# A fused attention and binary-weight layer on eight cores: the passage between its two stages rearranged

**Trace summary.** How to read it: one execution, slowest core, us unless ns; L and a number is a source line. 1 busy time by engine, 2 the same in 40 slices (tenths; PEclk the granted TensorE clock), 3 DMA queues, 4 the chain that set the end, 5 groups by cost and what they waited for, 6 DMA issues and landing times.

```text
span 1617.6 us, 31026 instructions; the slowest of 8 cores (1608.5 to 1617.6 us)
## 1 busy us (share of the span) xinstructions
PE 1406.1 (87%) x9090; PEld 809.8 (50%) x9224; DVE 1108.4 (69%) x2980; ACT 825.7 (51%) x1673; POOL 203.2 (13%) x368
## 2 busy tenths in 40 slices
PE   3669999999999999999999998225889999999994
PEld 2445665665665665665666665113334444444442
DVE  5868877777877877877877877233356666665754
ACT  4750776677776776776776776326002121212122
POOL 1000111111111211111121113001100000000000
PEclk9999999999999999999999999657899999999997
DMA  9542352452452452462462332962933424242221
GB/s 261 200 95 53 54 100 45 79 98 48 80 99 47 80 106 43 76 111 46 69 112 47 66 73 47 167 100 50 285 95 104 131 92 142 80 147 88 92 53 78
DMA packets 191267, 155.17 MB, mean 96 GB/s; under 512 B 168160, under 2 KB 176352, under 8 KB 182784
## 3 DMA queue, kind: packets, MB, share of 16 engines
q0 software_dynamic: 22656, 94.45, 25.9%
q1 hardware_dynamic: 168448, 58.73, 17.0%
HBM read 132.19 MB, written 29.36 MB: 100 GB/s over the span
## 4 chain that ended last, share of the span: by engine, by line
PE 69%; DVE 11%; issue 8%; ACT 5%; another core or an unknown queue 3%; DMA 2%; POOL 0%; ACTq 0%; DVEq 0%; SPq 0%; POOLq 0%
PE PQ L327 32%; PE PB L397 14%; PE PC L410 14%; PE PV L378 5%; PE PSA L361 4%; ACT XB L680 3%; DMA AFM<-xb 2%; DVE T L441 2%; DVE T L444 1%; DVE XB L553 1%; ACT LNXT L649 1%; DVE QN L518 1%; DVE QR L450 1%; DVE QST L457 1%
## 5 line engine op out<-in xcount | busy, mean ns | idle before, releaser
L327 PE MATMUL PQ<-WH,LNXT 128*128 128x384 bf16 x4096 | 763.0, 328 | 53.4 <-ACT LNXT L649 27.1
L327 PEld LDWEIGHTS PQ<-WH,LNXT 128*128 128x128 bf16 x4096 | 396.4, 98 | 316.3 <-issue 67.8
L680 ACT ACTIVATE XB<-PSA 128x512 bf16<-128x512 f32 (+3 forms) x640 | 330.5, 521 | 57.3 <-DVE LNC L531 45.9
L685 ACT ACTIVATE S4B<-XB 128x512 bf16<-128x512 bf16 (+3 forms) x380 | 220.7, 581 | 54.5 <-ACT XB L680 1.7
L397 PE MATMUL PB<-LNXT,AT 128*128 128x512 bf16 x994 | 224.4, 385 | 10.6 <-DVE X L582 9.0
L410 PE MATMUL PC<-SW,L2F 128*128 128x512 fp8e4 x1024 | 223.3, 379 | 0.0
L361 PE MATMUL PSA<-QFM,KFM 128*128 128x512 bf16 (+3 forms) x536 | 187.2, 355 | 6.7 <-ACT XB L680 5.3
L441 DVE TENSOR_TENSOR T<-PQ,CT 128x256 f32<-128x256 f32 x256 | 107.6, 420 | 115.9 <-PE PQ L327 114.7
L397 PEld LDWEIGHTS PB<-LNXT,AT 128*128 128x128 bf16 x1024 | 101.2, 99 | 134.4 <-issue 17.1
L735 POOL TENSOR_TENSOR S4B<-S4B,TRI 128x128 bf16<-128x128 bf16 x160 | 80.0, 501 | 697.4 <-ACT S4B L685 693.2
L410 PEld LDWEIGHTS PC<-SW,L2F 128*128 128x128 bf16 x1024 | 100.0, 98 | 121.0
(11 more groups left out here) (94 smaller groups left out, 1028.0 us busy)
## 6 DMA issues: line engine op xcount, KB each, us to landing
WH<-wqkv POOLq DMA_DIRECT2D x16, 1536.0 KB, 15.2
X<-xb POOLq DMA_DIRECT2D x16, 1024.0 KB, 5.6
out<-X POOLq DMA_DIRECT2D x16, 1024.0 KB, 4.5
XB<-fwt POOLq DMA_DIRECT2D x16, 512.0 KB, 17.3
attn_sc<-AFM SPq DMA_DIRECT2D x16, 512.0 KB, 4.9
LNXT<-wout POOLq DMA_DIRECT2D x4, 2048.0 KB, 40.4
AT<-attn_sc POOLq DMA_DIRECT2D x16, 512.0 KB, 6.2
XB<-xb SPq DMA_DIRECT2D x7, 1024.0 KB, 5.7
```

Of the source, the lines that this page charges most:

```text
L327: mm = t.matmul(PQ[m % 2][:, 0:384], LNXT[:, kc * N + m * 128:kc * N + m * 128 + 128], WH[par][:, kc * 384:(kc + 1) * 384], start=(kc == 0 ...
L680: s.activation(S2B[u % 4][:, 0:nj], PS[u % 4][:, 0:nj], ACTF.Square).then_inc(s2, 1)
L685: s.activation(S4B[u % 8][:, 0:nj], S2B[u % 4][:, 0:nj], ACTF.Square).then_inc(s4, 1)
```

**Starting point.**

- time, median of 3 executions: 1620.66 us (1620.07 to 1621.02)
- the profiled execution's own time: 1619.12 us
- span of its slowest core (core 6): 1617.6 us
- spans of the eight cores: 1608.5 to 1617.6 us
- PE matmul busy: 1406.1 us (87%)
- VectorE (DVE) busy: 1108.4 us (69%)
- ScalarE (ACT) busy: 825.7 us (51%)
- second squaring on ACT (L685), mean of one: 581 ns
- chain that ended last, by engine: PE 69%, DVE 11%, issue 8%, ACT 5%

**Reference program.**

```python
a = layernorm(x)
q, k, v = split(a @ w_qkv)                    # rope and layernorm on q and k, per head
s = tril((q @ k.T) ** 4)                      # per head
attn = (s / s.sum(-1)) @ v
x = x + layernorm(attn @ w_out)               # attn: heads side by side
alpha = mean(abs(weight), over inputs)        # one value per output
y = layernorm(x) @ (sign(weight) * alpha).T + bias
x = x + layernorm(y)
```

**Modification.**

- Every block of `LNXT` now holds 128 rows of the input (`m * E + kc * 128`), so that a block is free when its projection of the last head is done. `w_out` comes into these blocks one by one (16 loads of 128 rows): eleven during step 15, the other five after its last projection. Before, four loads of 512 columns were issued at the end of step 15.
- `fwload` of a block is issued one step (one head) earlier, at `m == 4`; so the last is issued in step 15, not 16. `fwsign` stays where it was.
- In step 16 the normalization of head 15's q and k is done by `m == 3`, its transposes are issued at `m == 3` and the gain is applied at `m == 8`.
- In the last head the vector engine takes three of four second squarings, not one of two.
- The last head is spilled in four groups of four row blocks. The first three chunks of attention rows and two of `x` are loaded for stage B as the SyncE program reaches them, into tiles that stage A no longer uses.
- `alpha` is summed in two parts within step 17, in the projection's PSUM banks, and written over the cosine table.
- The wait for the end of stage A is dropped for the tensor engine, and comes later in the vector and scalar programs.

```diff
 def squared_by_vector(h, u):
-    return h >= H - 2 and u % 2 == 1
+    return u % 4 != 0 if h == H - 1 else h == H - 2 and u % 2 == 1
...
+                if j == 4 * i + 3 and (h == H - 1 or i == NB - 1):
+                    yield 0.0, ("spill", h, i, 0)
             done += 1
-    yield 0.0, ("spill", h, 0, 0)
...
-                while normed < min(MC, (m + 1) * 16 / 13):
+                while normed < min(MC, (m + 1) * (16 / 13 if p < H else 4)):
...
-                if m == 12:
+                if m == (12 if p < H else 3):
                     yield ("final", p - 1, 0, 0)
-                if m == 15:
+                if m == (15 if p < H else 8):
                     yield ("gain", p - 1, 0, 0)
...
-            if m == 2 and 1 <= p <= H:
-                yield ("fwload", p - 1, 0, 0)
+            if m == 2 and p == 1:
+                yield ("fwload", 0, 0, 0)
             if m == 8 and 1 <= p <= H:
                 yield ("fwsign", p - 1, 0, 0)
+            if m == 4 and 1 <= p < H:
+                yield ("fwload", p, 0, 0)
+            if p == H - 1 and 1 <= m <= 11:
+                yield ("wout", m - 1, 0, 0)
+            if p == H + 1 and m in (4, 9):
+                yield ("alpha", m // 5, 0, 0)
...
         if p == H - 1:
-            yield ("wout", 0, 0, 0)
+            for m in range(11, MC):
+                yield ("wout", m, 0, 0)
...
-            stage_a_over(w)
-            for nb in range(4):
-                mm = t.matmul(PC[:, nb * 512:(nb + 1) * 512], ONE[:],
-                              ACC[:, nb * 512:(nb + 1) * 512], start=True, stop=True)
-            mm.then_inc(pal, 1)
+                elif kind == "alpha":
+                    w.wait_ge(ala, 16)
+                    w.wait_ge(vp, 256)
+                    w.wait_ge(alb, h)
+                    for nb in range(2):
+                        o = h * 1024 + nb * 512
+                        mm = t.matmul(PQ[nb], ONE[:], ACC[:, o:o + 512], start=True,
+                                      stop=True)
+                    mm.then_inc(pal, 1)
+
+            w.wait_ge(s2, 640)
+            w.wait_ge(d_wo, 256)
...
                 elif kind == "wout":
-                    w.wait_ge(pq, 256)
-                    for nb in range(4):
-                        g.dma_start(out=AP(LNXT, nb * 512, [[KC * N, 128], [N, 16], [1, 512]]),
-                                    in_=AP(wout, nb * 512, [[E, 128], [E * 128, 16], [1, 512]])
-                                    ).then_inc(d_wo[nb], 16)
+                    w.wait_ge(pq, 240 + h + 1)
+                    if h >= 11:
+                        w.wait_ge(d_qk[1], 240)
+                    g.dma_start(out=LNXT[:, h * E:(h + 1) * E],
+                                in_=wout[h * 128:(h + 1) * 128, :]).then_inc(d_wo, 16)
...
+                    first, blocks = (4 * a, 4) if h == H - 1 else (0, MC)
+                    turn = h // 2 + (a if h == H - 1 else 0)
+                    place = par * N + first * 128
+                    w.wait_ge(oh, 16 * h + first + blocks)
...
+                    if h == H - 1 and a == 2:
+                        w.wait_ge(pq, 240)
+                        w.wait_ge(d_as[0], 128)
+                        w.wait_ge(d_as[1], 128)
+                        for c in range(3):
+                            y.dma_start(out=AT[c][:], in_=AP(attn_h, c * 128 * H * 128,
+                                                             [[H * 128, 128], [1, H * 128]])
+                                        ).then_inc(d_ae[c], 16)
```

More of the change, by code:

```diff
@@ L176, in build_nc @@
         ONE = TE(nc.sbuf_tensor("ONE", [128, 128], F32))
+        CS = TE(nc.sbuf_tensor("CS", [128, 2 * MC * 128], BF16))
+        CT, ST = CS[:, 0:MC * 128], CS[:, MC * 128:2 * MC * 128]
+        ALPHB = CS.bitcast(F32)
+        WH0 = TE(nc.sbuf_tensor("WH0", [128, KC * 384], BF16))
+        AT = [WH0[:, i * N:(i + 1) * N] for i in range(3)]
+        QR = TE(nc.sbuf_tensor("QR", [128, MC * 256], F32))
+        BST = TE(nc.sbuf_tensor("BST", [128, 24], F32))
+        OST = TE(nc.sbuf_tensor("OST", [128, 24], F32))
+        BM = [TE(nc.sbuf_tensor(f"BM{i}", [128, 8], F32)) for i in range(5)]
+        OM = [TE(nc.sbuf_tensor(f"OM{i}", [128, 8], F32)) for i in range(2)]
+        CM = [TE(nc.sbuf_tensor(f"CM{i}", [128, 8], F32)) for i in range(2)]
+        P0 = TE(nc.psum_tensor("P0", [128, 2048], F32))
+        P1 = TE(nc.psum_tensor("P1", [128, 2048], F32))
+        PB, PC = P0, P1
+        PS = [P0[:, i * 512:(i + 1) * 512] for i in range(4)]
+        PQ = [P1[:, i * 512:(i + 1) * 512] for i in range(2)]
+        PV = P1[:, 1024:2048]
         C_ZERO, C_I128, C_I2048, C_EPS, C_TWO, C_ONE = 0, 1, 2, 3, 4, 5
@@ L184, in build_nc @@
             TA = sA.enter_context
-            CT = TA(nc.sbuf_tensor("CT", [128, MC * 128], BF16))
-            ST = TA(nc.sbuf_tensor("ST", [128, MC * 128], BF16))
             TRI = TA(nc.sbuf_tensor("TRI", [128, 128], BF16))
@@ L197, in build_nc @@
             XM = [TA(nc.sbuf_tensor(f"XM{i}", [128, 8], F32)) for i in range(2)]
-            WH = [TA(nc.sbuf_tensor(f"WH{i}", [128, KC * 384], BF16)) for i in range(2)]
-            QR = TA(nc.sbuf_tensor("QR", [128, MC * 256], F32))
+            WH = [WH0, TA(nc.sbuf_tensor("WH1", [128, KC * 384], BF16))]
             T1 = [TA(nc.sbuf_tensor(f"T1{i}", [128, 256], F32)) for i in range(2)]
@@ L215, in build_nc @@
             S4B += [LNC[:, 2064 + i * 512:2064 + (i + 1) * 512] for i in range(3)]
[L216 to L219, removed]
             def vpad(h, off, n):
@@ L237, in build_nc @@
             SW = TB(nc.sbuf_tensor("SW", [128, KC * E], FP8))
-            X = [TB(nc.sbuf_tensor(f"X{i}", [128, E], F32)) for i in range(5)]
+            X = [QR[:, 0:E], QR[:, E:2 * E]]
+            X += [TB(nc.sbuf_tensor(f"X{i}", [128, E], F32)) for i in range(2, 5)]
             Y = TB(nc.sbuf_tensor("Y", [128, E], F32))
-            ALPHB = TB(nc.sbuf_tensor("ALPHB", [128, E], F32))
             JUNK = TB(nc.sbuf_tensor("JUNK", [128, E], BF16))
@@ L243, in build_nc @@
             L2F = [TB(nc.sbuf_tensor(f"L2F{i}", [128, E], BF16)) for i in range(3)]
[L244 to L252, removed]
         d_gam, d_bet, d_bias = sem("d_gam"), sem("d_bet"), sem("d_bias")
         d_sw = sem("d_sw")
-        d_wo = [sem(f"d_wo{i}") for i in range(4)]
+        d_wo = sem("d_wo")
         d_ar = [sem(f"d_ar{i}") for i in range(3)]
         d_xr = [sem(f"d_xr{i}") for i in range(5)]
+        d_ae = [sem(f"d_ae{i}") for i in range(3)]
+        d_xe = [sem(f"d_xe{i}") for i in range(2)]
         d_l2 = [sem(f"d_l2{i}") for i in range(3)]
@@ L297, in build_nc, with rows_landed, x_landed @@
                 s4_at[u] = (s4, by_scalar)
+        def rows_landed(c):
+            return (d_ae[c], 16) if c < 3 else (d_ar[c % 3], 16 * (c // 3))
+        def x_landed(c):
+            if c < 2:
+                return d_xe[c], 16
+            return d_xr[c % 5], 16 * (c // 5 + (0 if c % 5 < 2 else 1))
         def stage_a_over(w):
@@ L304, in stage_a_over @@
             w.wait_ge(d_as[0], 128)
-            w.wait_ge(d_as[1], 128)
+            w.wait_ge(d_as[1], 176)
             w.wait_ge(d_fs[0], 128)
@@ L328, in project @@
                         PQ[m % 2][:, 0:384],
-                        LNXT[:, kc * N + m * 128:kc * N + m * 128 + 128],
+                        LNXT[:, m * E + kc * 128:m * E + (kc + 1) * 128],
                         WH[par][:, kc * 384:(kc + 1) * 384],
@@ L346, in tensor_program @@
                         for kc in range(8 * half, 8 * half + 8):
-                            mm = t.matmul(PSA[:, kc * 128:(kc + 1) * 128],
+                            mm = t.matmul(P0[:, kc * 128:(kc + 1) * 128],
                                           LNC[:, (m % 2) * E + kc * 128:
@@ L384, in tensor_program @@
                     mm.then_inc(pvd, 1)
-            stage_a_over(w)
-            for nb in range(4):
-                mm = t.matmul(PC[:, nb * 512:(nb + 1) * 512], ONE[:],
-                              ACC[:, nb * 512:(nb + 1) * 512], start=True, stop=True)
-            mm.then_inc(pal, 1)
+                elif kind == "alpha":
[9 more added lines that the diff above has]
+            w.wait_ge(d_wo, 256)
             for kind, c in row_steps():
                 if kind == "proj":
-                    w.wait_ge(d_ar[c % 3], 16 * (c // 3 + 1))
+                    w.wait_ge(*rows_landed(c))
                     w.wait_ge(o1, c)
                     for nb in range(4):
-                        w.wait_ge(d_wo[nb], 16)
                         for kc in range(KC):
@@ L404, in tensor_program @@
                     w.wait_ge(d_l2[c % 3], 16 * (c // 3 + 1))
-                    w.wait_ge(alb, 1)
+                    w.wait_ge(alb, 2)
+                    w.wait_ge(oh, 256)
                     w.wait_ge(d_sw, 16)
@@ L441, in rope @@
                 v.tensor_tensor(T1[b][:], PQ[b][:, 0:256],
-                                AP(CT, m * 128, [[MC * 128, 128], [0, 2], [1, 128]]),
```

(55 more changed lines are left out.)

**Predicted.** The prediction took two waits, 44.2 us in step 16 and 17.2 us before the output projection, to set the end of the first stage. 1620.7 - 44 - 17 - 3 + 7 gave about 1563; it said 1561 us, range 1548 to 1574.

**Effect.** The edit saved 3.0% of the run time.

The kernel after takes 1571.16 us (median; the kernel before beside it 1620.84), a ratio of 0.9696 with a 95% interval of 0.9677 to 0.9715. That is 49.7 us, or 3.0%, less. The time lies in the predicted range, 10 us above the predicted 1561. The profiled execution has a span of 1570.6 us on its slowest core, which is core 0 here and was core 6 before.

A forecast was written before the change was run, and what follows sets the result against it.

The forecast's parts named there:

- its slower case: Step 15: output weight's traffic holds up head 14's transposes; the 44 us wait moves, grows some 20; about 1625; slower: 0.03.
- Both large terms: Step 16's wait at the sign line, about 44 us, and the passage to the second stage, 17.2 us, both to go.
- Two waits set the end of the first stage: Between last projection and second stage: 44.2 us at step 16's sign line, 17.2 us from last attention matmul to output projection.
- The first wait: Step 16, vector engine at the last weight block's sign line: its load queued behind the output weight's; about 44 us goes.
- the normalizations bunched at the start of the step: Step 16: 32 normalizations bunched at its start delay squarings on the vector engine, costing 2 us.
- The 17.2 us would go nearly whole: Last attention matmul to output projection: 17.2 us goes nearly whole, since first rows are loaded before the last head ends.
- Rebalancing gains 3 us in step 17: Last head: the scalar engine loses ten second squarings of some 0.58 us, of which perhaps 3 us count.
- alpha there costs 3: Step 17: the alpha matmuls move in and still hold up scores, costing 3 us or so.
- The first output projection may meet a low clock: Start of the second stage: the first output projection may meet a low granted clock, costing 2 us.
- The later waits of the second stage: Second stage: waits for the sign matrix and row loads expected to stay covered by the first three projections.

**Why the prediction was right in its time, and where it was wrong.**

The main cause of the faster time is when the output weight is loaded. With that part alone the kernel took 1581.61 us instead of 1619.2, 37.6 of the 49.7 us; with the weight loaded in the same blocks, but all after the last projection, it took 1613.11, so 31.5 us are the time of issue by itself. The DMA engines need some 50 us for this weight (an estimate: 8.4 MB at the 158 GB/s seen at 1025 to 1065 us before). Before, most of that fell into step 16, which does the attention of head 14 and no projection, and which waited for it; now eleven of the sixteen blocks are issued in step 15 (152 GB/s there, where 2 GB/s ran before), in which the tensor engine is busy with the last projection, 15.00 of 15 us. Step 15 is no longer for it: head 13's spill, which marks its end, starts at 1003.8 us before and after (median of the eight cores).

The other 12 us are the passage from the last attention matmul to the second stage. There the last head's spill in four groups, the early loads of rows and the moved alpha matmuls act together, and no run takes them apart.

The prediction's own terms add up to 1563.7 us, and it gave 1561 without a reason for the difference; its slower case, 20 us more and 17 less, is 1623.7 and not 1625. The time lies 3 us within the slow end of the range. Both large terms, step 16 and the passage, came out short, so it is there without errors that cancel.

- **Two waits set the end of the first stage: 44.2 us in step 16, in which the vector engine stands at the signs of the second weight's last block, and 17.2 us from the last attention matmul to the first output projection.** Right: after the change the first is gone and the second is 4.3 us or less. The 17.2 are counted from a matmul of the chain; the last attention matmul of all ended at 1123.99 us, so the wait was 16.4.
- **The first wait would go whole, since the last weight block is issued a head earlier and most of the output weight in step 15.** The wait went, but the reason that the prediction gave first, the one load queued behind the output weight, is the step that failed. That wait was only the first in a row. With the earlier issue alone the kernel took 1602.67 us, 17 less and not 44: the signs no longer waited, and the transposes of head 15, issued from another queue while the DMA engines were full, then held the vector engine for 28.7 us. With that earlier issue undone in the kernel after, it took 1573.35 us, 2.2 more than with it. The other half of the sentence, the output weight moved into step 15, is what did the work.
- **The strongest way to a slower time: the traffic in step 15 holds up the transposes of head 14, and the wait only changes its place.** This did not happen; step 15 ended no later. A wait that changes its place did happen in the run with the early weight block alone, where the traffic was still in step 16: it went to the transposes of head 15, and was 28.7 us and not longer than the 44.2.
- **So the gain in step 16 was mis-sized too: -35.9 us, where the sum had -44 and +2.** The change normalizes head 15's q and k early in step 16, transposes them early and applies their gain early. The prediction gave 2 us for the normalizations bunched at the start of the step and nothing for the early gain. The vector engine runs its program in order, and at the early gain it waits 4.5 us for transposes that SyncE could issue only after head 13's spill, whose transpose took 20.9 us under the weight's traffic (the last head's took 4.3 in the kernel before, with no such traffic); the scalar engine then waits 4.8 us for a squaring and the tensor engine 7.6. With the gain late again the kernel took 1566.36 us, 4.8 less; with the normalization spread and the transposes late as well 1562.92, 8.2 less.
- **The 17.2 us would go nearly whole.** On the slowest core the 16.4 us became 4.3; on the other seven cores 0.1 to 1.7 us are left of 14.9 to 17.2. On the slowest core the last attention matmul ends at 1086.26 us and the output projection starts at 1090.56, since the rows of attention are still on their way:

```profile
1078.27 5.05 DMA AFM<-OUTH
...
1083.95 6.47 DMA WH<-attn_sc
...
1090.56 16.16 PE P L431 x64
```

  SyncE issues these loads behind the third spill of the last head, whose transpose takes 5.05 us, while the rows they read were spilled by the first. Issuing them earlier was not tried.
- **Rebalancing gains 3 us in step 17, alpha there costs 3.** Step 17 went from 34.4 to 33.5 us: the two nearly cancel, as the sum had it. What each is worth by itself was not tried.
- **The first output projection may meet a low clock, 2 us.** Right: 16.16 us for 64 matmuls, at a mean granted clock of 0.85 in that stretch, against 13.8 at 1.00 before (the windows, after on core 0 and before on core 6; the third number from the end is the clock):

```profile
1090.00:1107.00 17.00, 16.14 (x64) 6.75 (x64) 2.29 (x4) 0.00 (x0) 3.33 (x5) 0.85 0.69 199
1140.00:1154.00 14.00, 13.89 (x63) 6.13 (x63) 4.39 (x4) 0.00 (x0) 0.84 (x2) 1.00 0.99 311
```

  In finer windows the clock after is 1.00 (2.4 GHz) until 1088 us, falls to 0.50 (1.2 GHz) while the tensor engine waits for its rows, stays there until 1094, in the first part of the projection, and is 1.00 again from 1096. Before, it is 0.50 too while the engine waits, and until 1138, under the first of the alpha matmuls, and 1.00 in the projection. So before, the alpha matmuls ran in the slow stretch, and now the projection does. It costs 2.2 us against the run with the output weight by blocks alone, which keeps alpha in front (13.95 us). But the alpha matmuls are not needed for a fast projection: with the weight block's load put back in the kernel after, six of the eight cores took 13.97 us without them, at 0.1 to 0.5 us between attention and projection, and the core that waited 3.8 us took 16.48. The gap does not explain all: one core of the kernel after took 16.60 with a gap of 0.2. Moving alpha alone was not tried.
- **The later waits of the second stage stay covered.** Right: from the first output projection to the end it takes 480.0 us, 2.8 more than before, of which 2.4 are the first projection.

The differences on the slowest cores add up: -0.8 before step 16, -35.9 in it, -0.9 in step 17, -12.2 to the first output projection and +2.8 behind it are the 47.0 us between the two profiled spans.

**What to carry to other kernels.**

A long load belongs under a stretch in which nothing waits for a transfer, even if that means cutting it into pieces that follow the release of their buffers. It may not be enough to move the one transfer that was waited for: here that gave 17 of 44 us, since the next one that was needed met the same full engines. Before moving a step earlier in an in-order program, look at what its inputs wait for there: the early gain made the vector engine stand where it had had other work. And work that is taken out of a gap may have borne the low clock for the work behind it: unless the gap goes too, that work meets the low clock itself.

**What the runs showed of the hardware that was not expected.**

- A transpose by DMA can take five times as long, and more, beside traffic on another queue. The transpose of a head's spill landed in 4.30 us without other traffic (the last head in the kernel before) and in 20.9 under the weight's traffic (head 13 in the kernel after), and there it holds SyncE for 16.25 us at its issue instead of 1.9, so that SyncE's next transposes start late as well. With the weight's sixteen loads all issued at the end of step 15 it landed in 52.1 us. The Trainium skill, DMA: Bandwidth & Descriptors, Issuing engines are not separate DMA queues, says that transfers started by different engines run on the same 16 DMA engines and interleave; the trace agrees, with 20.9 us against 4.30.
- The weight, loaded from 32-bit values into 16-bit ones, keeps the DMA engines full at 152 to 184 GB/s of what the profile counts as moved (10 us windows from 1015 to 1065 us in the kernel before), while the transfers without a conversion at the start of the second stage run at 311 to 339 GB/s (1140 to 1175 us, same kernel). That fits a load limited by the bytes read, but the profile doesn't count those apart, so the reason stays open.
- All DMA engines at work under step 15 cost its projection nothing that the rows show: PE busy 15.00 of 15 us at 152 GB/s against 14.89 at 2 GB/s, and in the next 15 us 13.80 at 170 GB/s against 13.96 at 1 GB/s.
